# Four PSUM pairs shared by gate/up and down products in the last stage of a two-layer transformer kernel

## The chip, the cores and the metric

The kernel runs on one Trainium2 chip, the same program on all 8 cores. Two cores share one of the four sequences; each of them has half of the work of layer 1. The metric is the device time of the slowest core, in microseconds (us), as a median over runs. A difference of less than about 0.2% (2.2 us) can't be told from no change by a measurement of this kernel.

## The reference, cut to what matters

Two layers, each with attention and a feed-forward part, with a layer norm after each residual sum. The change lies in the last feed-forward part:

```python
# x: (4, 4096, 1024) float32
x = _layernorm(x + _L0_attn_ref(x, Wq, Wk, Wv, Wo))        # causal softmax attention, d_k = 128
x = _layernorm(x + _L0_ffn_ref(x, Wr, A, Bw))              # two of eight low-rank experts
x = _layernorm(x + _L1_attn_ref(x, mask, S_n, W_Q, W_K, W_V))   # retention with decay 0.99
x = _layernorm(x + _L1_ffn_ref(x, w_gate, w_up, w_down))

def _L1_ffn_ref(x, w_gate, w_up, w_down):      # int weights, hidden size 3072, scale 1/127
    gate = einsum('bsd,hd->bsh', x, w_gate / 127)
    up   = einsum('bsd,hd->bsh', x, w_up / 127)
    h = silu(gate) * up
    return einsum('bsh,dh->bsd', h, w_down / 127)
```

## The kernel before, in words

Each engine has one long program in an order written out by hand (`pe_prog`, `act_prog`, `dve_prog`, `pool_prog`, `sp_prog`), and the engines meet only in semaphores. The first part of the program (`for p in range(NP)`) interleaves both attentions and the expert layer. The last stage is the feed-forward part of layer 1. It is all that the change touches, and it begins when TensorE (PE) reaches line 661.

The last stage takes 2,048 tokens in four **blocks** of 512 (`q` = 0 to 3). Each block has two phases on PE:

- **Gate/up** (L661): for each of 24 hidden groups `h` (`NH` = 24, 128 hidden units each), 8 matmuls of 128x512 make the gate product in one PSUM bank, and 8 make the up product in another. A group is thus 16 matmuls. ScalarE (ACT, L814) takes silu of the gate bank, and VectorE (DVE, L1089) multiplies it with the up bank into the bf16 tile `hs[h]`.
- **Down** (L677): for each of 4 token tiles `j` and each half of the 1,024 outputs, 24 matmuls run over the hidden groups with the `hs` tiles as weights. One `j` is 48 matmuls. DVE adds the residual and takes statistics in `ln4` (L1005 evicts a bank, L1008 gathers statistics), ACT normalises in `ln4_act` (L835), and SyncE (SP, L1284) stores.

There are eight PSUM banks `pb[0]` to `pb[7]`. In the last stage before the change banks 0 to 3 are two pairs for gate/up, used in turn (`f % 2`, with `f` the running group number), and banks 4 to 7 are two pairs for the down product, used in turn as well. PE waits before a bank is used again:

```python
if f >= 2:                          # gate/up, L656 to L658
    t.wait_ge(gs_sb, f - 1)         # silu of group f-2 is done
    t.wait_ge(hs_sb, f - 1)         # product of group f-2 is done
if f >= 2:                          # down, here f = 4q + j
    t.wait_ge(y4_sb, 2 * (f - 1))   # both halves of down tile f-2 are evicted
```

silu goes to one of two tiles `gs` (the old `maskA` and `mid`), which is why ACT also waits for the product of group f-2 before it writes one.

Beside this work ACT and DVE make the input of the *next* block, the layer norm after the retention. `ln3_sum` (L984, L841 on DVE) adds an attention tile that SP loads from `od` (L1207) to a residual tile gathered by GpSimd (POOL), and takes statistics; `ln3_act` (L687, L690, L827 on ACT) makes the inverse deviation and normalises two tiles; SP transposes them into `x3T` (L1195). The table `LN3_H = ((20, 24), (8, 17), (8, 17))` sets at which group `h` of block 0, 1 and 2 the two pairs of tiles are treated: sums at `h` and `h+1`, and the normalising at `h+2` on ACT between two silus. An entry of 24 lies behind the last group. `ln4` of tiles 0, 1 and 2 of a block stands behind its groups and these sums in DVE's program, and `ln4` of tile 3 stands at the head of the next block's, ahead of its first product. `ln4` of the first two tiles of a block reuses the float32 buffers `yb` and so waits for the normalised tiles of the next block (`x3_sb`).

PE begins a block when the four transposes of its input have landed (`x3T_ld`).

Of the kernel before, what the change touches and what calls it, by code (L numbers as in the profile page):

```python
# [12 lines left out]
AF = mybir.ActivationFunctionType  # L13
# [6 lines left out]
INV127 = 1.0 / 127.0  # L20
# [4 lines left out]
NH = HID // 128  # L25
# [164 lines left out]
def r_order(end=NP):  # L190

    order = []
    for p in range(end):
        order += r_groups(p) + [("wo", 0, i // 2, i % 2) for i in range(8) if p == wo_at(0, i)]
    return order
# [26 lines left out]
def build_F():  # L222
# [25 lines left out]
    with contextlib.ExitStack() as st_:  # L248
# [4 lines left out]
        def at(off, n, dt=BF16):  # L253
            v = arena[:, off // 2:(off + n) // 2]
            return v if dt == BF16 else v.bitcast(dt)
# [25 lines left out]
        mid = at(o_mid, KB)  # L281
# [24 lines left out]
        yb = [at(o_y + 4 * KB * i, 4 * KB, F32) for i in range(2)]  # L306
# [3 lines left out]
        maskA = at(o_mask, KB)  # L310
# [18 lines left out]
        wg_s = [at(o, 2 * KB) for o in o_pair] + [at(o_acc, 2 * KB)]  # L329
        wu_s = [at(o + 2 * KB, 2 * KB) for o in o_pair] + [at(o_col, 2 * KB)]  # L330
        wg_s = [v.rearrange("p (c f) -> p c f", c=8) for v in wg_s]
        wu_s = [v.rearrange("p (c f) -> p c f", c=8) for v in wu_s]
        wd_blk = [at(o, 16 * KB).rearrange("p (c f) -> p c f", c=8) for o in (o_T, o_x2, o_M)]
        x3T = x2T
        hs = [at(o_qm + KB * h, KB) for h in range(NH)]
        gs = [maskA, mid]
        x3r = [at(o_ost + 2 * KB * i, 2 * KB) for i in range(2)]

        wr_s = e(nc.sbuf_tensor("wr_s", [128, 64], BF16))
# [28 lines left out]
        pb = [e(nc.psum_tensor(f"pb{i}", [128, 512], F32)) for i in range(8)]  # L368

        def sem(name):  # L370
            return e(nc.semaphore(name))
# [10 lines left out]
        r_ring = Ring(pb[5:8], [sem(f"r_mm{i}") for i in range(3)],  # L382
                      [sem(f"r_ev{i}") for i in range(3)], r_order(), len(r_order(RS_FREE)))
        m_ring = Ring(pb[3:5], [sem(f"m_mm{i}") for i in range(2)],
                      [sem(f"m_ev{i}") for i in range(2)], m_order())
# [6 lines left out]
        y4_sb, bn4, ln4_mv, ln4_rs, ln4_nb, y4_out = map(  # L392
            sem, ("y4_sb", "bn4", "ln4_mv", "ln4_rs", "ln4_nb", "y4_out"))
# [13 lines left out]
        gu_mm, gs_sb, hs_sb, dn_mm = map(sem, ("gu_mm", "gs_sb", "hs_sb", "dn_mm"))  # L407
        y_st = [sem(f"y_st{i}") for i in range(2)]

        def pe_prog(t):  # L410
# [238 lines left out]
            for q in range(4):  # L649
                for i in range(4):  # L650
                    t.wait_ge(x3T_ld[i], 16 * (q + 1))
                for h in range(NH):
                    f = NH * q + h
                    if q == 0:
                        t.wait_ge(ld_pair[h], 32 if h == NH - 1 else 16)
                    if f >= 2:  # L656
                        t.wait_ge(gs_sb, f - 1)
                        t.wait_ge(hs_sb, f - 1)  # L658
                    for wsb, bank in ((wg_s[h], pb[2 * (f % 2)]), (wu_s[h], pb[2 * (f % 2) + 1])):
                        for ch in range(NCH):  # L660
                            mm = t.matmul(bank[:], wsb[:, ch, :], x3T[q % 2][:, ch, :],  # L661
                                          start=(ch == 0), stop=(ch == 7))
                        mm.then_inc(gu_mm, 1)
                if q == 0:
                    r_ring.wait_emptied(t, *[("O", 7, c) for c in range(4)])
                for j in range(4):
                    f = 4 * q + j
                    if f >= 2:
                        t.wait_ge(y4_sb, 2 * (f - 1))
                    for half in range(2):  # L670
                        bank = pb[4 + 2 * (f % 2) + half]
                        for h in range(NH):
                            if j == 0 and half == 0:
                                t.wait_ge(hs_sb, NH * q + h + 1)
                                if q == 0 and h % 8 == 0:
                                    t.wait_ge(ld_wd[h // 8], 16)
                            mm = t.matmul(bank[:], hs[h][:, 128 * j:128 * (j + 1)],  # L677
                                          wd_blk[h // 8][:, h % 8, 512 * half:512 * (half + 1)],
                                          start=(h == 0), stop=(h == NH - 1))
                        mm.then_inc(dn_mm, 1)  # L680

        def act_prog(s):
# [60 lines left out]
            for p in range(NP):  # L743
# [5 lines left out]
                for k, j in steps_at(p):  # L749
# [5 lines left out]
                    if n >= first_step(NSUM) + 4:  # L755
                        s.wait_ge(acc_sb, n - 3 - first_step(NSUM))
                    s.activation(pt[n % 4][:, q0:512], pb[n % 2][:, q0:512], AF.Exp,  # L757
                                 scale=SCALE_QK).then_inc(ex_sb, 1)
# [46 lines left out]
            for q in range(4):  # L805
                if q:
                    ln4_act(s, rstd, 4 * q - 1)
                for h in range(NH + 3):
                    f = NH * q + h
                    if h < NH:  # L810
                        s.wait_ge(gu_mm, 2 * f + 1)
                        if f >= 2:
                            s.wait_ge(hs_sb, f - 1)
                        s.activation(gs[f % 2], pb[2 * (f % 2)][:], AF.Silu, scale=INV127).then_inc(gs_sb, 1)  # L814
                    for i in range(2):
                        if q < 3 and h == LN3_H[q][i] + 2:
                            ln3_act(s, rstd, q + 1, i)
                for j in range(3):
                    ln4_act(s, rstd, 4 * q + j)
            ln4_act(s, rstd, 15)  # L820

        def ln3_act(s, rstd, q, p):
            c = 2 * q + p + 1
            rstd(rs2[:], mv2[:, :, 1], ln3_mv, c, ln3_rs)
            s.wait_ge(ln3_nb, c)
            for i in range(2):
                s.activation(o_tile(4 * q + 2 * p + i), yb[i], AF.Identity, scale=rs2[:, i:i + 1],  # L827
                             bias=nb2[:, i:i + 1]).then_inc(x3_sb, 1)

        def ln4_act(s, rstd, f):  # L830
            b = f % 2
            rstd(rs4[:, b:b + 1], mv4[:, b, 1:2], ln4_mv, f + 1, ln4_rs)
            s.wait_ge(ln4_nb, f + 1)
            yt = yb[b][:, 0:512] if f == 15 else yb[b]
            s.activation(yt, yt, AF.Identity, scale=rs4[:, b:b + 1],  # L835
                         bias=nb4[:, b:b + 1]).then_inc(y4_out, 1)

        def dve_prog(v):
# [153 lines left out]
            def ln3_bias(q, p):  # L992
                neg_bias(nb2[:], mv2[:, :, 0], rs2[:], ln3_rs, 2 * q + p + 1, ln3_nb)

            def ln4(f):
                b = f % 2
                v.wait_ge(x3r_ld[b], 16 * (f // 2 + 1))
                if f % 4 < 2 and f < 12:
                    v.wait_ge(x3_sb, 4 * (f // 4 + 2))
                else:  # L1000
                    v.wait_ge(y_st[b], 16 * (f // 2))
                for half in range(2):
                    v.wait_ge(dn_mm, 2 * f + half + 1)
                    hf = slice(512 * half, 512 * (half + 1))
                    v.scalar_tensor_tensor(yb[b][:, hf], pb[4 + 2 * b + half][:], INV127,  # L1005
                                           x3r[b][:, hf], OP.mult, OP.add).then_inc(y4_sb, 1)
                    v.wait_ge(y4_sb, 2 * f + half + 1)
                    v.bn_stats(st4[:, b, 6 * half:6 * (half + 1)], yb[b][:, hf]).then_inc(bn4, 1)  # L1008
                v.wait_ge(bn4, 2 * f + 2)
                v.bn_aggr(mv4[:, b, :], st4[:, b, :]).then_inc(ln4_mv, 1)  # L1010
                neg_bias(nb4[:, b:b + 1], mv4[:, b, 0:1], rs4[:, b:b + 1], ln4_rs, f + 1, ln4_nb)
                if f == 15:
                    v.wait_ge(ln4_nb, 16)
                    v.tensor_scalar(yb[1][:, 512:1024], yb[1][:, 512:1024], rs4[:, 1:2], nb4[:, 1:2],
                                    OP.mult, OP.add).then_inc(y4_half, 1)
# [65 lines left out]
            for q in range(4):  # L1081
                if q:
                    ln4(4 * q - 1)
                for h in range(NH + 3):
                    f = NH * q + h
                    if h < NH:
                        v.wait_ge(gu_mm, 2 * f + 2)
                        v.wait_ge(gs_sb, f + 1)
                        v.scalar_tensor_tensor(hs[h], pb[2 * (f % 2) + 1][:], INV127, gs[f % 2], OP.mult,  # L1089
                                               OP.mult).then_inc(hs_sb, 1)  # L1090
                    for i in range(2):
                        if q < 3 and h in (LN3_H[q][i], LN3_H[q][i] + 1):
                            ln3_sum(4 * (q + 1) + 2 * i + h - LN3_H[q][i])
                        if q < 3 and h == LN3_H[q][i] + 2:
                            ln3_bias(q + 1, i)
                for j in range(3):
                    ln4(4 * q + j)
# [261 lines left out]
```

## Time and profile before

| | |
|---|---|
| time, median of 3 runs | 1098.08 us (1097.96 to 1098.19) |
| time of the profiled execution | 1094.77 us |
| its span on the slowest core (core 4) | 1093.2 us |
| spans of the eight cores | 1085.7 to 1093.2 us |
| mean granted TensorE clock of the eight cores | 0.981 to 0.984 |
| PE busy | 1015.2 us, 93% of the span |
| DVE, ACT, POOL busy | 484.3, 412.8, 47.6 us |
| chain that ended last | PE 75%, DVE 8%, issue 6%, DMA 5%, ACT 4% |
| of it gate/up matmuls (L661), down matmuls (L677) | 26%, 13% of the span |

### The profile page before, as it was taken

Reading aid. Unit: us, or ns where it says so; the run is one execution under the profiler, and the core shown is the slowest. Engines: PE = TensorE matmul, PEld = TensorE weight load, DVE = VectorE, ACT = ScalarE, POOL = GpSimd, SP = SyncE. Lnnn points to the kernel's source line nnn. Section 1 sums busy time; section 2 is a strip of 40 time slices with the busy share of each in tenths; the row PEclk is TensorE's granted clock in tenths of the full one; section 3 lists DMA queues with packets and bytes.
Section 4 is the critical chain, followed back from the end, with each engine's and each line's share of the span. In section 5 each row is a group of like instructions: output and inputs, shape, how many; then the busy total and the mean of one; then the engine's idle time right before and its main releaser. Section 6 shows DMA issues by size and latency. Waiting matters only on the chain.

```text
span 1093.2 us, 15977 instructions; the slowest of 8 cores (1085.7 to 1093.2 us)
## 1 busy us (share of the span) xinstructions
PE 1015.2 (93%) x5090; PEld 481.6 (44%) x5190; DVE 484.3 (44%) x890; ACT 412.8 (38%) x671; POOL 47.6 (4%) x68
## 2 busy tenths in 40 slices
PE   3779779899999999999999999999999999999997
PEld 1444334445444444444444444444444444444443
DVE  1151747695775869574462233423322323222123
ACT  2463265564654556545351113223312233221111
POOL 3002000000000000000203001000000000000000
PEclk9988979999999999999999999999999999999999
DMA  9968563814335644435869995313212031110001
GB/s 167 200 136 119 101 148 62 190 44 94 112 89 130 147 121 88 126 92 105 195 129 176 172 167 131 107 58 77 58 39 97 12 66 40 60 57 1 1 29 67
DMA packets 121874, 109.58 MB, mean 100 GB/s; under 512 B 80067, under 2 KB 96452, under 8 KB 121796
## 3 DMA queue, kind: packets, MB, share of 16 engines
q1 hardware_dynamic: 100596, 71.33, 24.9%
q0 software_dynamic: 21200, 37.24, 21.2%
q8 instruction: 45, 0.74, 0.3%
q14 instruction: 33, 0.27, 0.1%
HBM read 97.56 MB, written 25.17 MB: 112 GB/s over the span
## 4 chain that ended last, share of the span: by engine, by line
PE 75%; DVE 8%; issue 6%; DMA 5%; ACT 4%; DVEq 0%; SPq 0%; POOL 0%; ACTq 0%; another core or an unknown queue 0%; POOLq 0%
PE pb L661 26%; PE pb L677 13%; PE pb L581 10%; PE pb L603 4%; PE pb L613 4%; PE pb L588 3%; DMA arena<-xT 3%; PE pb L569 2%; DVE st L841 2%; PE pb L469 2%; PE pb L457 2%; DVE arena L938 2%; PE pb L608 2%; PE pb L595 1%; DMA arena<-x 1%
## 5 line engine op out<-in xcount | busy, mean ns | idle before, releaser
L661 PE MATMUL pb<-arena 128*128 128x512 bf16 x1506 | 331.7, 379 | 6.1 <-DVE arena L1089 4.2
L661 PEld LDWEIGHTS pb<-arena 128*128 128x128 bf16 x1536 | 149.7, 98 | 187.2 <-issue 7.8
L677 PE MATMUL pb<-arena 128*128 128x512 bf16 x752 | 167.4, 382 | 3.6 <-DVE arena L1005 2.7
L1089 DVE SCALAR_TENSOR_TENSOR arena<-pb,arena 128x512 bf16<-128x512 f32 x96 | 66.0, 691 | 233.8 <-PE pb L661 186.5
L814 ACT ACTIVATE arena<-pb 128x512 bf16<-128x512 f32 x96 | 56.6, 597 | 224.8 <-PE pb L661 219.0
L581 PE MATMUL pb<-arena 128*128 128x512 bf16 x498 | 121.6, 385 | 2.4 <-issue 1.8
L677 PEld LDWEIGHTS pb<-arena 128*128 128x128 bf16 x768 | 75.5, 98 | 94.9 <-issue 5.5
L841 DVE BATCH_NORM_STATS2 st<-arena 128x6 f32<-128x512 f32 x160 | 102.9, 685 | 10.7 <-DVE arena L956 3.2
L757 ACT ACTIVATE arena<-pb 128x512 bf16<-128x512 f32 (+2 forms) x144 | 78.9, 557 | 41.2 <-PE pb L457 30.9
L581 PEld LDWEIGHTS pb<-arena 128*128 128x128 bf16 x512 | 50.3, 99 | 62.4 <-issue 5.4
L1050 DVE TENSOR_TENSOR arena<-arena 128x512 f32<-128x512 f32 (+3 forms) x100 | 65.2, 652 | 26.0 <-ACT arena L757 24.9
L705 ACT ACTIVATE arena<-pb 128x512 bf16<-128x512 f32 x64 | 38.1, 595 | 89.5 <-PE pb L581 88.4
L1005 DVE SCALAR_TENSOR_TENSOR arena<-pb,arena 128x512 f32<-128x512 f32 x32 | 22.1, 690 | 88.9 <-PE pb L677 84.2
L588 PE MATMUL pb<-arena 128*128 128x512 bf16 x250 | 59.2, 379 | 0.3
L613 PE MATMUL pb<-arena 128*128 128x512 bf16 x220 | 56.8, 379 | 1.7 <-ACT arena L705 1.4
L687 ACT ACTIVATE rs<-mv,epsc 128x2 f32<-128x2 f32 (+3 forms) x49 | 14.3, 293 | 113.9 <-DVE mv L1010 89.8
L457 PE MATMUL pb<-arena 128*128 128x512 bf16 (+3 forms) x139 | 52.7, 379 | 4.9 <-ACT arena L757 2.9
L469 PE MATMUL pb<-arena 128*128 128x512 bf16 (+2 forms) x140 | 53.5, 382 | 3.1 <-ACT arena L764 1.4
L603 PE MATMUL pb<-arena 128*128 128x512 bf16 x218 | 52.1, 379 | 0.7 <-DVE arena L938 0.5
L938 DVE SCALAR_TENSOR_TENSOR arena<-pb,rinv,arena 128x512 f32<-128x512 f32 x64 | 47.1, 740 | 11.9 <-DMA arena<-x 7.2
L871 DVE SCALAR_TENSOR_TENSOR arena<-arena,pb 128x512 f32<-128x512 f32 x48 | 32.9, 686 | 41.6 <-PE pb L613 37.0
L956 DVE SCALAR_TENSOR_TENSOR arena<-arena,pb 128x512 f32<-128x512 bf16 x64 | 43.1, 679 | 13.9 <-PE pb L549 12.6
(126 smaller groups left out, 869.8 us busy)
## 6 DMA issues: line engine op xcount, KB each, us to landing
arena<-x SPq DMA_DIRECT2D x32, 512.0 KB, 5.7
arena<-wgu POOLq DMA_DIRECT2D x23, 512.0 KB, 14.8
x2d<-arena SPq DMA_DIRECT2D x32, 256.0 KB, 2.6
y<-arena SPq DMA_DIRECT2D x15, 512.0 KB, 2.9
arena<-xT POOLq DMA_DIRECT2D x7, 1024.0 KB, 24.6
arena<-wdT POOLq DMA_DIRECT2D x3, 2048.0 KB, 68.2
od<-arena SPq DMA_DIRECT2D x32, 128.0 KB, 1.9
arena<-od SPq DMA_DIRECT2D x16, 256.0 KB, 4.8
```

The lines of the kernel that those rows point to most:

```text
L457: mm = t.matmul(pb[n % 2][:, q0:512], KT[:, 128 * j:128 * (j + 1)], QT[k % 2][:, q0:512], start=True, stop=not diag)
L469: mm = t.matmul(pb[2][:, q0:512], V0[:, 128 * j:128 * (j + 1)], pt[n % 4][:, q0:512], start=(j == 0), stop=(j == 4 * k + 3))
L581: mm = t.matmul(bank[:], M_s[:, ch, 128 * m:128 * (m + 1)], x2T[n % 2][:, ch, :], start=(ch == 0), stop=(ch == 7))
L588: mm = t.matmul(bank[:], x2T[n % 2][:, ch, 128 * i:128 * (i + 1)], wv1_s[:, ch, :], start=(ch == 0), stop=(ch == 7))
L603: t.matmul(bank[:], Sp[:, ch, 128 * c:128 * (c + 1)], QmT[:, ch, :], start=(ch == 0), stop=False)
L613: mm = t.matmul(bank[:], x2[n % 2][i][:, 128 * m:128 * (m + 1)], Vp[i], start=(i == 0), stop=(i == 3))
L661: mm = t.matmul(bank[:], wsb[:, ch, :], x3T[q % 2][:, ch, :], start=(ch == 0), stop=(ch == 7))
L677: mm = t.matmul(bank[:], hs[h][:, 128 * j:128 * (j + 1)], wd_blk[h // 8][:, h % 8, 512 * half:512 * (half + 1)], start=(h == 0), stop=(h = ...
L757: s.activation(pt[n % 4][:, q0:512], pb[n % 2][:, q0:512], AF.Exp, scale=SCALE_QK).then_inc(ex_sb, 1)
L841: v.bn_stats(dst[:, 6 * h:6 * (h + 1)], src[:, 512 * h:512 * (h + 1)]).then_inc(seen, 1)
L938: ring.empties(v.scalar_tensor_tensor(dst, ring.bank(key)[:], rinv[:, 4 * (k % 4) + j:4 * (k % 4) + j + 1], dst, OP.mult, OP.add), key)
L1089: v.scalar_tensor_tensor(hs[h], pb[2 * (f % 2) + 1][:], INV127, gs[f % 2], OP.mult, OP.mult).then_inc(hs_sb, 1)
```

## The change

The eight banks become four pairs, `(0,1)`, `(2,3)`, `(4,5)`, `(6,7)`. Gate/up group `h` uses pair `h % 4`, and down tile `j` uses pair `j`. PE now waits for the product of group h-4 (from `h` = 4 on), for the eviction of down tile `h` of the block before (`h` below 4), and before down tile `j` for the product of group 20+j, the last one in that pair. In block 0 group 2 waits until the last users of banks 4 to 7 are evicted; this wait stood ahead of the first down tile. silu goes straight to `hs[h]`, and DVE multiplies it there in place; ACT no longer waits for DVE, and waits once a block for the down products that read the old `hs`. The order of instructions is the same on every engine; only banks, tiles and waits differ.

```diff
-        gs = [maskA, mid]
...
-                    if f >= 2:
-                        t.wait_ge(gs_sb, f - 1)
-                        t.wait_ge(hs_sb, f - 1)
-                    for wsb, bank in ((wg_s[h], pb[2 * (f % 2)]), (wu_s[h], pb[2 * (f % 2) + 1])):
+                    if h >= 4:
+                        t.wait_ge(hs_sb, f - 3)
+                    elif q:
+                        t.wait_ge(y4_sb, 2 * (4 * (q - 1) + h + 1))
+                    elif h == 2:
+                        m_ring.wait_emptied(t, ("bs", 7, 3, 0), ("bs", 7, 3, 1))
+                        r_ring.wait_emptied(t, *[("O", 7, c) for c in range(4)])
+                    for wsb, bank in ((wg_s[h], pb[2 * (h % 4)]), (wu_s[h], pb[2 * (h % 4) + 1])):
...
-                if q == 0:
-                    r_ring.wait_emptied(t, *[("O", 7, c) for c in range(4)])
                 for j in range(4):
-                    f = 4 * q + j
-                    if f >= 2:
-                        t.wait_ge(y4_sb, 2 * (f - 1))
+                    t.wait_ge(hs_sb, NH * q + 21 + j)
                     for half in range(2):
-                        bank = pb[4 + 2 * (f % 2) + half]
+                        bank = pb[2 * j + half]
...
-                        if f >= 2:
-                            s.wait_ge(hs_sb, f - 1)
-                        s.activation(gs[f % 2], pb[2 * (f % 2)][:], AF.Silu, scale=INV127).then_inc(gs_sb, 1)
+                        if q and h == 0:
+                            s.wait_ge(dn_mm, 8 * q)
+                        s.activation(hs[h], pb[2 * (h % 4)][:], AF.Silu, scale=INV127).then_inc(gs_sb, 1)
...
-                    v.scalar_tensor_tensor(yb[b][:, hf], pb[4 + 2 * b + half][:], INV127,
+                    v.scalar_tensor_tensor(yb[b][:, hf], pb[2 * (f % 4) + half][:], INV127,
...
-                        v.scalar_tensor_tensor(hs[h], pb[2 * (f % 2) + 1][:], INV127, gs[f % 2], OP.mult,
+                        v.scalar_tensor_tensor(hs[h], pb[2 * (h % 4) + 1][:], INV127, hs[h], OP.mult,
                                                OP.mult).then_inc(hs_sb, 1)
```

## Rows read from the trace of the kernel before

**Rows 1.** The page: busy us of each engine, share of the span, instructions.
```profile
PE 1015.2 (93%) x5090; PEld 481.6 (44%) x5190; DVE 484.3 (44%) x890; ACT 412.8 (38%) x671; POOL 47.6 (4%) x68
```

**Rows 2.** Spans and granted clock of the cores.
```profile
core 1: 1091.2 us, clock 0.982
...
core 3: 1091.5 us, clock 0.983
core 4: 1093.2 us, clock 0.981
...
core 7: 1092.4 us, clock 0.982
```

**Rows 3.** Timeline of PE in the last stage, core 4: start, us, what, [idle before].
```profile
578.65 83.04 PE L661 MATMUL pb<-arena 128*128 128x512 bf16 x376
661.53 20.88 PE L677 MATMUL pb<-arena 128*128 128x512 bf16 x94
685.12 22.57 PE L677 MATMUL pb<-arena 128*128 128x512 bf16 x94 [2.71 <-DVE arena L1005]
707.53 45.35 PE L661 MATMUL pb<-arena 128*128 128x512 bf16 x204
753.83 31.24 PE L661 MATMUL pb<-arena 128*128 128x512 bf16 x141 [0.96 <-DVE arena L1089]
786.38 7.07 PE L661 MATMUL pb<-arena 128*128 128x512 bf16 x32 [1.30 <-DVE arena L1089]
793.28 41.60 PE L677 MATMUL pb<-arena 128*128 128x512 bf16 x188
834.72 45.35 PE L661 MATMUL pb<-arena 128*128 128x512 bf16 x204
...
920.12 41.60 PE L677 MATMUL pb<-arena 128*128 128x512 bf16 x188
961.55 83.33 PE L661 MATMUL pb<-arena 128*128 128x512 bf16 x377
```

**Rows 4.** Timeline of DVE around the first two down evictions, core 4.
```profile
682.90 0.69 DVE L1005 SCALAR_TENSOR_TENSOR arena<-pb,arena 128x512 f32<-128x512 f32 x1 [2.64 <-ACT arena L827]
...
684.31 0.67 DVE L1005 SCALAR_TENSOR_TENSOR arena<-pb,arena 128x512 f32<-128x512 f32 x1
...
707.80 0.69 DVE L1005 SCALAR_TENSOR_TENSOR arena<-pb,arena 128x512 f32<-128x512 f32 x1 [3.69 <-PE pb L677]
```

**Rows 5.** Window of core 4 behind that stall: busy us and count of PE, PEld, DVE, ACT, POOL, clock.
```profile
684.00:692.00 8.00, 6.88 (x25) 2.81 (x26) 5.08 (x11) 2.89 (x6) 0.00 (x0) 0.79 0.65 182
```

**Rows 6.** Timeline of ACT in block 1, core 4, groups 11 and 12 at its end.
```profile
748.61 2.37 ACT L827 ACTIVATE arena<-arena,nb,rs 128x1024 bf16<-128x1024 f32 x2 [0.36 <-DVE nb L970]
...
752.30 1.09 ACT L814 ACTIVATE arena<-pb 128x512 bf16<-128x512 f32 x2
```

**Rows 7.** Timeline of DVE: late products in block 1, first of block 3, core 4.
```profile
753.00 1.29 DVE L1089 SCALAR_TENSOR_TENSOR arena<-pb,arena 128x512 bf16<-128x512 f32 x2 [4.48 <-ACT arena L814]
...
967.92 0.69 DVE L1089 SCALAR_TENSOR_TENSOR arena<-pb,arena 128x512 bf16<-128x512 f32 x1 [3.35 <-ACT arena L814]
```

**Rows 8.** Timeline of SP: the last transpose for block 1; its line's landing times.
```profile
683.99 1.30 SPq L1195 DMA_TRANSPOSE arena<-arena  x1
...
DMA to landing us min/median/max: 3.1/3.3/4.4
```

**Rows 9.** Timelines of PE on cores 1, 3 and 7 (two rows), last stage.
```profile
683.17 22.56 PE L677 MATMUL pb<-arena 128*128 128x512 bf16 x96 [2.08 <-DVE arena L1005]
...
685.12 20.88 PE L677 MATMUL pb<-arena 128*128 128x512 bf16 x96 [1.79 <-DVE arena L1005]
...
686.02 20.88 PE L677 MATMUL pb<-arena 128*128 128x512 bf16 x96 [1.60 <-DVE arena L1005]
...
785.59 7.07 PE L661 MATMUL pb<-arena 128*128 128x512 bf16 x32 [1.31 <-DVE arena L1089]
```

**Rows 10.** Window of core 4 over the rest of the stage behind the last stall.
```profile
920.00:1080.00 160.00, 159.08 (x727) 72.33 (x740) 39.25 (x67) 30.07 (x48) 0.00 (x0) 1.00 0.09 30
```

## The prediction

> **What bounds the kernel now.** I read four views in this order. First the page: PE is busy for 93% of the span [rows 1]: it is the bound, and ACT, DVE and the DMAs cost time only where PE stands still. Second, the timeline of PE through the last stage [rows 3]. In block 0 the gate/up phase is one unbroken stretch of 83.04 us, that is 24 groups of 3.46 us. A down phase without a stop takes 834.72 - 793.28 = 41.44 us. Against these two measures the other phases are longer:
>
> - down phase of block 0: 707.53 - 661.53 = 46.00 us, **4.56 us too long**. It holds a stop of 2.71 us ahead of tile 2 (96 of its 192 matmuls are done), released by DVE at L1005.
> - gate/up of block 1: 793.28 - 707.53 = 85.75 us. The unbroken phase measured in the same way, start to start, is 661.53 - 578.65 = 82.88 us, so this one is **2.87 us too long**. It holds stops of 0.96 and 1.30 us, released by DVE's product.
> - gate/up of block 2: 920.12 - 834.72 = 85.40 us, **2.52 us too long**, with two stops of the same kind.
> - gate/up of block 3: a stretch of 83.33 us against 83.04 us, **0.29 us too long**.
>
> The sum is 10.24 us on core 4. Third, what ACT and DVE do at the stops. In block 1 ACT normalises two tiles from 748.61 for 2.37 us and begins the next two silus, of groups 11 and 12, only at 752.30 [rows 6]; DVE waits 4.48 us for ACT and makes the product of group 11 from 753.00 to about 753.7 [rows 7]. PE could have begun group 13 at 707.53 + 13 x 3.455 = 752.4, or 752.7 with the 0.29 us that block 3 shows at a block's head, but it needs the pair of group 11 and begins at 753.83 [rows 3]. With two pairs, one group of PE time is all the delay that a product may have; the normalising between two silus takes more. At the stop of the down phase, DVE evicts the halves of tile 0 at 682.90 and 684.31 [rows 4]. The tile's first half was complete after 24 matmuls, at 661.53 + 24 x 0.216 = 666.7, some 16 us before, but `ln4` waits until the tiles of the next block are normalised (L827). PE wants tile 0's banks back for tile 2. Fourth, the window behind this stop: the mean granted clock is 0.79 over the 8 us from 684 to 692 [rows 5], a mix of 2.4 and 1.2 GHz, and 8 us at 0.79 lose 0.21 x 8 = 1.7 us. The same shows in the stretch behind the stop, 22.57 us against 20.88 for as many matmuls ahead of it [rows 3]. The 4.56 us are thus 2.71 of waiting, 1.69 of lower clock after it, and 0.16 of restart.
>
> **The change part by part.**
>
> *Gate/up on four pairs.* Group h waits for the product of group h-4 in place of h-2, so a product may come 2 x 3.46 = 6.9 us later than before. Block 1: the product of group 11 ends at about 753.7; PE asks for it at group 15, which begins at 707.53 + 15 x 3.455 = 759.4. That leaves 5.7 us in place of a miss. The late product of group 20 (it released PE at 786.38, [rows 3]) is asked for by down tile 0, which uses the same pair and begins two groups, 6.9 us, later, so the same 5 us or more are left. Block 2 has the same pattern with smaller stops. The 0.29 us at the head of a block come from the first product, which stands behind `ln4` of the last tile and a table load and begins at 967.92, 6.4 us into block 3 [rows 7]; group 2 no longer asks for it, group 4 does at 13.8 us. Gain: 2.87 + 2.52 + 0.29 = **5.68 us**, on each core: core 7 has the same stop of 1.31 us in block 1 [rows 9].
>
> *Down on four pairs.* Tile j waits for the product of group 20+j in place of the eviction of tile j-2. Tiles 0 to 3 never wait for `ln4` within a block. The stop of block 0 goes, and with it the lower clock that followed it. Gain on core 4: **4.56 us**. It is less elsewhere [rows 9]: on core 1 the stop is 2.08 us and the stretch behind it 22.56 us against 20.88 undisturbed, 2.08 + 1.68 + 0.16 = 3.92 us; cores 3 and 7 stop for 1.79 and 1.60 us with no slower stretch behind, 1.95 and 1.76 us.
>
> *New waits of PE.* Group h of blocks 1 to 3, h below 4, waits for the eviction of down tile h. The nearest is tile 3: its second half is evicted from 707.80, 0.27 us after the block begins, to 708.5 [rows 4]; group 3 begins 10.4 us into the block. That leaves 9.4 us. Tiles 0 to 2 were evicted earlier. Behind this wait in PE's program stands everything, but it does not bind. In block 0 group 2 waits for the last evictions of the retention; PE reaches it 6.9 us after its last product there, and an eviction by DVE takes 0.69 us. It costs nothing.
>
> *silu straight into `hs`, product in place.* As many instructions of the same shapes as before, all beside PE: two silus take 1.09 us [rows 6] and a product 0.69 us [rows 7]. If the product in place took 0.1 us more, it would eat 0.1 of more than 5 us. ACT loses its wait for DVE and gains one for the down products, which PE has issued ahead of the gate product that ACT waits for anyway: nothing.
>
> *What is late next.* With the down phase of block 0 shorter, block 1 begins at 703.0 on core 4. Its input: the last transpose is issued at 683.99 and lands at most 4.4 us later [rows 8], 14 us early. No instruction moves on any queue, SP's and POOL's included. After the last matmul the tail is the same.
>
> **The sum.** The slowest core changes. Core 4: 1093.2 - 10.24 = 1083.0. Core 1: 1091.2 - 5.68 - 3.92 = 1081.6. Core 3: 1091.5 - 5.68 - 1.95 = 1083.9. Core 7: 1092.4 - 5.68 - 1.76 = **1085.0** [rows 2, 9]. The span of the slowest falls by 8.2 us, the profiled execution's time from 1094.77 to 1086.6. The median of the runs shown, 1098.08, is 3.3 us above the profiled execution; nothing in the change acts on that part, so I take off the same 8.2 and come to **1089.8 us**. Bounds of the gain: 7.4 us if the slowest core of the timed runs has the small stop, 10.2 us if it has the large one.
>
> A rule that speaks against it: for a kernel whose matmuls waited on loads, the Trainium skill (TensorE: Matmul & The Clock Gate, on HAM oscillation in real kernels) reports that double buffering in PSUM gave no further gain; by that the sum would be 0. Here the stops are released by DVE, not by a DMA, so the rows speak for a gain.
>
> **The rivals.**
>
> - *The same, with a bigger gain (0.11).* In the timed runs the slowest core is one that stops long and runs slower after it. For: core 4 is the slowest here and is such a core [rows 2, 3]. Against: without the stop it is core 7 that ends last. Gain 10.2 us: 1087.9.
> - *Only the down phase gains (0.08).* The products are late for a longer time than one group shows, so that the stops come two groups later. For: each of ACT's detours is followed by two silus in a row. Against: after 753.00 DVE makes two products in 1.29 us [rows 7] and is level again. Then core 4 gives 1093.2 - 4.56 = 1088.6, core 7 gives 1090.6, a gain of 2.6: 1095.5.
> - *Nothing (0.05).* PE stands still at the same places for something that the wait for DVE hid, or ACT and DVE lose in the next groups what PE gains. Against: PE goes on at 753.83, 0.1 us after the product, and at 685.12, 0.1 us after the second eviction [rows 3, 4]. The time stays at 1098.1. The Trainium skill's sentence on double buffering, above, is this rival.
> - *Slower by the new coupling (0.02).* Gate/up of a block now needs the banks of the down tiles, so a late `ln4` stops PE at group 3, or earlier. It decides from an `ln4` that is 9.4 us later than in the rows. To end above the present time all three block starts must lose 8.2 / 3 = 2.7 us, so `ln4` must be 12.1 us late each time. At 15 us late: +3 x 5.6 - 8.2 = +8.6, 1106.7. For: `ln4` does wait for loads, for stores and for the next block's tiles. Against: even tile 0 of block 0, some 16 us late, is evicted at 685.0 [rows 4], 18 us before block 1 would begin.
> - *Slower by the clock (0.02).* Denser work brings the granted clock down. Every us of PE work at 1.2 GHz costs 0.5 us, so 16.4 us of it would eat the gain; 25 us of it end at 1089.8 + 12.5 = 1102.3. Against: core 4 is busy for 159.08 of 160 us at a clock of 1.00 with all eight cores in the same stage [rows 10]. The Trainium skill (the same page, what is said there on the peak-current limiter) holds that a die goes to 13/16 of its clock when three of its cores run dense matmuls. By that the 160 us would show 0.81, and they show 1.00: the trace does not agree.
>
> **How the numbers follow.** The forecast, all stops gone and core 7 or one like it the slowest, has 0.72. The likeliest time is 1089.8. The range has to hold 8 in 10: it takes the forecast and the bigger gain (0.83 together) with about 0.5 us for runs at the lower end, 1087.4, and at the upper end one slower stretch of 1.7 us that falls elsewhere plus some tenths of a stop that stays, 1092.4. Faster by over 0.2%: 0.72 + 0.11 + 0.08 = 0.91. Within 0.2% (2.2 us, about what can be told from no change): 0.05. Slower: 0.04.
>
> **What the profile after should show.** PE's timeline with no stop at all between the first gate/up matmul and the last down matmul; gate/up phases of 82.9 us and down phases of 41.4 us in all four blocks, 497.2 us together on every core; clock 1.00 throughout; silu and product still 0.60 and 0.69 us; ACT's wait at its table loads unchanged. DVE's products of groups 11 and 20 in block 1 still late by 4 to 5 us, with no stop of PE. A core with small stops, 7 or 3, as the slowest. It would prove wrong if PE stopped at the head of a block (L1005), if product or silu were longer, or if the clock fell behind 684 us without a stop ahead of it.

## The result, and the profile after

The changed kernel takes **1087.03 us** (median of six runs, 1086.02 to 1087.69) against 1098.24 us for the kernel before in the same runs. The ratio is **0.9898** (95% interval 0.9883 to 0.9913), a gain of 11.2 us. The prediction said faster, 1089.8 us, with a range from 1087.4: the direction is right, and the time lies 0.4 us below the range. In some executions the cores of one die, at times of both, ran at a lower granted clock, down to a mean of 0.81, and took up to 188 us longer; the ratios leave these out, and so do the times of the in-place edit and of the doubled load on the changed kernel, while the other medians are over all runs and would change by 0.2 us at most without them, by 0.7 us for the table.

The timeline of PE in the last stage, on core 7, the slowest after the change, answers to [rows 3] (start, us, what):

```profile
581.13 83.04 PE L664 MATMUL pb<-arena 128*128 128x512 bf16 x384
664.01 41.60 PE L676 MATMUL pb<-arena 128*128 128x512 bf16 x192
705.45 83.04 PE L664 MATMUL pb<-arena 128*128 128x512 bf16 x384
788.33 41.60 PE L676 MATMUL pb<-arena 128*128 128x512 bf16 x192
829.77 83.04 PE L664 MATMUL pb<-arena 128*128 128x512 bf16 x384
912.65 41.60 PE L676 MATMUL pb<-arena 128*128 128x512 bf16 x192
954.09 83.04 PE L664 MATMUL pb<-arena 128*128 128x512 bf16 x384
1036.97 41.60 PE L676 MATMUL pb<-arena 128*128 128x512 bf16 x192
```

Not one row has a wait in brackets. Every gate/up phase takes 82.88 us from start to start and every down phase 41.44 us, and so on all eight cores within 0.01 us. The window over the stage on this core shows a granted clock of 1.00, PE busy for 414.57 of 416 us:

```profile
664.00:1080.00 416.00, 414.57 (x1921) 187.75 (x1919) 125.80 (x212) 105.49 (x156) 7.57 (x8) 1.00 0.20 55
```

What was late before is as late as before; only PE no longer waits for it. DVE's timeline of the same core has the late products of groups 11 and 12 of block 1, as in [rows 7], and the first eviction of down tile 0 in block 0, which answers to [rows 4]:

```profile
750.62 1.29 DVE L1088 SCALAR_TENSOR_TENSOR arena<-pb,arena 128x512 bf16<-128x512 f32 x2 [4.48 <-ACT arena L813]
```

```profile
687.55 0.69 DVE L1004 SCALAR_TENSOR_TENSOR arena<-pb,arena 128x512 f32<-128x512 f32 x1 [2.64 <-ACT arena L826]
```

The wait of DVE for ACT is again 4.48 us. The second row is the important one. The down phase began at 664.01 here, so the eviction comes 23.54 us into it. In the profile before it came 682.90 - 661.53 = 21.37 us into it on core 4, and PE stopped for 2.71 us. An estimate from these figures: with the old wait this core would have stopped for 2.71 + 23.54 - 21.37 = 4.88 us, where the old profile showed 1.60 us on the same core. Over the eight cores the profile after has this distance between 21.2 and 24.5 us, which makes would-be stops of 2.5 to 5.8 us. The profile before, from which the prediction took its stops, had 1.60 to 2.71 us.

In that profile the old slowest core ended at 1093.2 us, and the new one ends at 1085.4 us:

```profile
core 2: 1085.0 us, clock 0.979
...
core 4: 1077.5 us, clock 0.986
...
core 7: 1085.4 us, clock 0.982
```

From profile to profile the gain is thus 1093.2 - 1085.4 = 7.8 us, near the 8.2 us of the sum. The runs gained 11.2 us. The profile after is of a typical execution (1087.06 us), the one before of an execution 3.3 us faster than the median. The experiments had to find these 3 us.

### The profile page after: what moved, and what is told of

Its sections match the earlier page's. It is cut to its first block, busy times and chain, and to the rows that moved or that the text cites. A ratio compares the mean times of both kernels' runs of the same rounds, so it can differ in the third digit from the quotient of the medians.

```text
span 1085.4 us, 15894 instructions; the slowest of 8 cores (1077.5 to 1085.4 us)
## 1 busy us (share of the span) xinstructions
PE 1019.2 (94%) x5190; PEld 482.2 (44%) x5190; DVE 484.0 (45%) x890; ACT 413.0 (38%) x671; POOL 47.6 (4%) x68
## 4 chain that ended last, share of the span: by engine, by line
PE 82%; DVE 6%; DMA 5%; issue 4%; ACT 2%; POOL 0%; SPq 0%; DVEq 0%; ACTq 0%; POOLq 0%
PE pb L664 31%; PE pb L676 15%; PE pb L580 10%; PE pb L602 4%; PE pb L612 4%; PE pb L587 3%; DMA arena<-xT 3%; DVE arena L937 2%; PE pb L468 2%; PE pb L456 2%; PE pb L568 2%; PE pb L417 2%; PE pb L607 2%; DVE st L840 2%; PE pb L594 1%
## 5 line engine op out<-in xcount | busy, mean ns | idle before, releaser
L840 DVE BATCH_NORM_STATS2 st<-arena 128x6 f32<-128x512 f32 x160 | 102.9, 685 | 10.7 <-DVE arena L955 3.2
L456 PE MATMUL pb<-arena 128*128 128x512 bf16 (+2 forms) x144 | 55.2, 383 | 4.3 <-ACT arena L756 3.2
L468 PE MATMUL pb<-arena 128*128 128x512 bf16 (+2 forms) x144 | 55.2, 383 | 1.5 <-ACT arena L763 1.4
## 6 DMA issues: line engine op xcount, KB each, us to landing
arena<-xT POOLq DMA_DIRECT2D x7, 1024.0 KB, 25.1
```

The costliest lines, as they stand in the source:

```text
L456: mm = t.matmul(pb[n % 2][:, q0:512], KT[:, 128 * j:128 * (j + 1)], QT[k % 2][:, q0:512], start=True, stop=not diag)
L468: mm = t.matmul(pb[2][:, q0:512], V0[:, 128 * j:128 * (j + 1)], pt[n % 4][:, q0:512], start=(j == 0), stop=(j == 4 * k + 3))
L840: v.bn_stats(dst[:, 6 * h:6 * (h + 1)], src[:, 512 * h:512 * (h + 1)]).then_inc(seen, 1)
```

## The experiments

Ten runs follow, two of them of the unchanged kernels. Two theories stood at the start. **Long stop**: the stop ahead of down tile 2 in block 0 varies from execution to execution, and the profile before had caught it short. **Early part**: the 3.3 us by which the timed runs stood above the profiled execution came from elsewhere.

**The kernel before, once more** (no edit).

> The kernel before once more, unchanged, for a second profile of it. The change gained 11.2 us in the timed runs where the sum from one profile gave 8.2. Theory (long stop): the stop ahead of down tile 2 in block 0 is set by loads, and the profile before caught it short (1.6 to 2.7 us); another execution shows it at 3 us or more on several cores, with a lower clock after it, and the slowest core's down phase of block 0 at 48 us or more. Rival (early part): the 3 us that the timed runs stand above the profiled one come from before the last stage; the stop is 1.6 to 2.7 us again on all cores. Both: gate/up phases of 82.9, 85.75, 85.4 and 83.2 us, time 1098.1.

Measured: 1097.69 us (ratio 1.0000, 0.9988 to 1.0012). The timeline of PE on its slowest core, core 6:

```profile
579.46 83.04 PE L661 MATMUL pb<-arena 128*128 128x512 bf16 x376
662.34 20.88 PE L677 MATMUL pb<-arena 128*128 128x512 bf16 x94
687.21 22.57 PE L677 MATMUL pb<-arena 128*128 128x512 bf16 x94 [3.98 <-DVE arena L1005]
709.61 45.35 PE L661 MATMUL pb<-arena 128*128 128x512 bf16 x204
755.91 31.24 PE L661 MATMUL pb<-arena 128*128 128x512 bf16 x141 [0.95 <-DVE arena L1089]
```

and DVE's on that core, with the sum of attention tile 7 ahead of the eviction:

```profile
677.12 1.23 DVE L984 TENSOR_TENSOR arena<-arena 128x1024 f32<-128x1024 bf16 x1 [3.47 <-DMA arena<-od]
...
684.98 0.69 DVE L1005 SCALAR_TENSOR_TENSOR arena<-pb,arena 128x512 f32<-128x512 f32 x1 [2.64 <-ACT arena L827]
```

The stops are 2.50 to 3.98 us on the eight cores, and the down phase of block 0 takes 45.57 to 48.09 us, 5.47 us too long in the mean of the cores, where the first profile has 3.30 us. All other phases are those of the first profile to a few hundredths. The expected figure of 48 us on the slowest core was 0.7 too high (47.27), but the stop does vary, as the first theory says. It is not the whole difference. The slowest core began the last stage at 579.46 us, where it was 578.65 in the first profile [rows 3], and it lost 11.52 us in the stage against 10.24. Of the 2.1 us between the two spans, 1.3 thus lie in the stop and the lower clock behind it, and 0.8 ahead of the stage; in the mean of the eight cores it is 2.2 and 1.6 us. The early part has a share too. The sum of the prediction worked anew from this profile: core 6 would end at 1095.3 - 5.68 - 5.83 = 1083.8 us, core 1 (1094.6 us, down phase 4.90 us too long) at 1084.0 us and last. The gain would be 1095.3 - 1084.0 = **11.3 us**, against 11.2 measured. That it agrees so well is luck in part: taken off this execution's own 1096.87 us, 11.3 gives 1085.6 us, 1.4 below what the changed kernel takes.

**Each old wait put back by itself.** The first edit, in the down phase:

```diff
                     t.wait_ge(hs_sb, NH * q + 21 + j)
+                    if 4 * q + j >= 2:
+                        t.wait_ge(y4_sb, 2 * (4 * q + j - 1))
```

> The changed kernel with the old wait of the down phase put back (tile j waits for the eviction of tile j-2), the banks left as they are. Long stop: 5 to 7 us slower than the changed kernel, 1092 to 1094; down phase of block 0 at 46 to 48 us on the slowest core, the other phases undisturbed. Early part: 1.8 to 4.6 us slower, 1089 to 1091.6.

Measured: 1093.64 us, ratio to the kernel before 0.9964 (0.9952 to 0.9977), 6.6 us above the changed kernel (which gave 1087.01 us on this chip too, below). The stop is back (core 0, the slowest):

```profile
688.74 22.57 PE L678 MATMUL pb<-arena 128*128 128x512 bf16 x94 [3.96 <-DVE arena L1006]
```

The down phases of block 0 take 45.90 to 48.48 us with stops of 2.76 to 4.61 us; all other phases are without a stop. The time is outside what the early part allows (at most 1091.6 us).

The second edit, in gate/up:

```diff
+                    if f >= 2:
+                        t.wait_ge(hs_sb, f - 1)
                     if h >= 4:
                         t.wait_ge(hs_sb, f - 3)
```

> The changed kernel with the old wait of the gate/up phase put back (group h waits for the product of group h-2), banks left as they are. Both theories: the head of blocks 1 to 3 loses 0.29 us, block 1 also 2.58 and block 2 also 2.23, 5.7 us in all on each core: 1092.7; down phases 41.4 us. If it is much more or less than 5.7, the gate/up term of the sum was the wrong one.

Measured: 1092.57 us, ratio 0.9953 (0.9940 to 0.9966), 5.5 us above the changed kernel. PE on core 5, the slowest:

```profile
750.84 31.24 PE L666 MATMUL pb<-arena 128*128 128x512 bf16 x144 [1.07 <-DVE arena L1090]
783.50 7.07 PE L666 MATMUL pb<-arena 128*128 128x512 bf16 x32 [1.42 <-DVE arena L1090]
```

On most cores PE loses 3.20, 2.85 and 0.40 us in blocks 1, 2 and 3, 6.45 us in all where the kernel before loses 5.68. Each stop is about 0.11 us longer in this form; PE passes a second wait behind the one that releases it, which is the likely reason and was not tried alone. The 5.5 us in time are near the term of 5.68 us and 0.95 less than PE loses here. The six runs lie between 1091.80 and 1093.97 us, so a difference of this size can't be assigned.

**Both put back.** The two edits together:

> The changed kernel with both old waits put back, banks left as they are. If these two waits are the whole of the change's effect, this is the kernel before again, up to 0.8 us more for the slightly longer stops that the gate wait showed (6.45 in place of 5.68 us a core): 1097.5 to 1098.8, and its loss against the changed kernel is the sum of the two single ones within 1.5 us. If the sharing of banks itself gained something, it stays clearly under 1097.

Measured: 1097.67 us, ratio 0.9998 (0.9987 to 1.0010), and 10.7 us above the changed kernel run beside it. The two single losses, 6.6 and 5.5 us, add to 12.1. Taken in the other order, the down wait costs 1097.67 - 1092.57 = 5.1 us where the gate wait is already back, and the gate wait 1097.67 - 1093.64 = 4.0 us where the down wait is. With the two waits back, the four shared pairs give nothing beyond the interval of about 1.4 us: within it, the waits are the whole effect.

**Only silu into `hs` and the product in place**, on the kernel before:

```diff
-                        if f >= 2:
-                            s.wait_ge(hs_sb, f - 1)
-                        s.activation(gs[f % 2], pb[2 * (f % 2)][:], AF.Silu, scale=INV127).then_inc(gs_sb, 1)
+                        if q and h == 0:
+                            s.wait_ge(dn_mm, 8 * q)
+                        s.activation(hs[h], pb[2 * (f % 2)][:], AF.Silu, scale=INV127).then_inc(gs_sb, 1)
```

> The kernel before with only silu written into hs and the product in place, pairs and the waits of TensorE as before. Both theories: within 0.5 us of the kernel before, 1098.1; silu 0.60 us and product 0.69 us as before; all five stops there. If ScalarE's wait for VectorE mattered, the stops of gate/up would be shorter by some tenths.

Measured: 1096.4 and 1097.2 us, against 1097.3 for the kernel before beside it; two runs, too few for an interval. The groups of its page:

```profile
L1088 DVE SCALAR_TENSOR_TENSOR arena<-pb,arena 128x512 bf16<-128x512 f32 x96 | 66.0, 691 | 233.8 <-PE pb L660 186.5
L813 ACT ACTIVATE arena<-pb 128x512 bf16<-128x512 f32 x96 | 56.5, 597 | 224.4 <-PE pb L660 218.8
```

691 and 597 ns, as before, and the gate/up stops are 0.95, 1.30 and 0.95 us again. ScalarE's wait for VectorE made no difference to the stops. One core of this profile stopped for 5.37 us in the down phase, the longest in an otherwise unchanged kernel.

**Three pairs for gate/up in place of four**, the fourth for down tile 0 (the bank of a group becomes `h % 3`, and the waits for the down tiles move with the pairs):

```diff
-                    if h >= 4:
-                        t.wait_ge(hs_sb, f - 3)
+                    if h >= 3:
+                        t.wait_ge(hs_sb, f - 2)
...
-                        bank = pb[2 * j + half]
+                        bank = pb[(6, 0, 2, 4)[j] + half]
```

> The changed kernel with three pairs for gate/up (group h on pair h mod 3, waiting for the product of group h-3) and the down tiles on pairs 3, 0, 1, 2. By the rows the latest product (group 11 of block 1) misses its group by 1.3 us at two pairs, and one more pair gives 3.46 us: no stop, all phases 82.9 and 41.4 us, 1087.0. Rival (a detour of ScalarE delays more than one product by more than a group): stops of up to 1 us remain in blocks 1 and 2, 1088 to 1089.

Measured: 1086.63 us, ratio 0.9895 (0.9879 to 0.9911), beside 1087.01 us for the changed kernel; all phases 82.88 and 41.44 us on all cores. The delay of a product is less than two groups, as the rows said, and the fourth pair buys nothing that can be seen here.

**The changed kernel once more**, beside the last two:

> The changed kernel unchanged, on the same chip as the others of this call: 1086 to 1088, no stop in the last stage. The first eviction of down tile 0 in block 0 comes 21 to 24.5 us after the down phase begins, as in the first profile of it, so that the old wait would have stopped TensorE for 2.5 to 5.8 us.

Measured: 1087.01 us, ratio 0.9900 (0.9883 to 0.9917), no stop. The first eviction comes 20.8 to 25.1 us into the down phase: a wider spread than expected, up to a would-be stop of 6.4 us.

**The table.** Does the stop end when the tiles of block 1 are normalised?

```diff
-LN3_H = ((20, 24), (8, 17), (8, 17))
+LN3_H = ((13, 20), (8, 17), (8, 17))
```

> The kernel before with one number pair changed: the input tiles of block 1 are summed at groups 13 and 20 of block 0 in place of 20 and 24, banks and waits as before. Theory (the stop of the down phase is the chain of sums, transposes and loads behind the tiles of block 1, and ends when they are normalised): the down phase of block 0 falls to 41.4 us on every core; the gate/up phase of block 0 takes 1 to 3 us of stops like those of blocks 1 and 2, so the time is 2.5 to 5 us under the kernel before, 1093 to 1095. Rival (tile 0 is evicted late for another reason, as its residual load): the stop stays at 2.5 us or more and the time at 1097.7 or above.

Measured: 1110.60 us, 12 us slower than before (ratio 1.0121, 1.0099 to 1.0143). Neither expectation came true. PE and DVE on the slowest core, core 6:

```profile
671.76 0.59 PE L661 MATMUL pb<-arena 128*128 128x512 bf16 x1 [11.10 <-DVE arena L1089]
672.57 4.16 PE L661 MATMUL pb<-arena 128*128 128x512 bf16 x14 [0.22 <-issue]
676.57 5.13 PE L677 MATMUL pb<-arena 128*128 128x512 bf16 x23
684.49 35.73 PE L677 MATMUL pb<-arena 128*128 128x512 bf16 x154 [2.80 <-DVE arena L1089]
```

```profile
668.41 1.22 DVE L984 TENSOR_TENSOR arena<-arena 128x1024 f32<-128x1024 bf16 x1 [13.79 <-DMA arena<-x2d,gidx_s]
```

DVE stands for 13.79 us before the sum of tile 6, waiting for the residual that POOL gathers, and the products queue behind it. The gather stands behind the down weights in POOL's program, which the kernel before issues from 581 us on and whose loads land 68 us after their issue at the median. On this core POOL issued the gather at 631.23 us; the gathers took up to 37.0 us to land, where the kernel before has 3.8 to 8.2, and from 620 to 675 us POOL's queue took 86% of the DMA engines' time. That the weights hold the gather back fits these figures and was not tried alone. The second stop has another releaser than before: a product, not the eviction of tile 0, which is no longer in the way. This says that the sums cannot be moved this far forward while the gathered residual lands so late, and leaves the question of the stop's end to the next pair.

**One load made twice**, on the kernel before and on the changed one:

```diff
+                if f == 7:
+                    s.dma_start(out=o_tile(f), in_=od[128 * cb:128 * (cb + 1), 1024 * q:1024 * (q + 1)]
+                                ).then_inc(o_twice, 16)
+                    s.wait_ge(o_twice, 16)
                 s.dma_start(out=o_tile(f), in_=od[128 * cb:128 * (cb + 1), 1024 * q:1024 * (q + 1)]
```

> The kernel before, with the load of attention tile 7 (the second of the two that the sums behind group 24 of block 0 wait for) made twice, one after the other. Theory (the stop in the down phase ends a fixed time, 10.8 us less the lead, after the sum of tile 7 begins, and that sum waits for this load): the sum begins 3.5 to 4.5 us later, the stop grows by as much on every core, to 5.5 to 8.5 us, and the time by 3.5 to 6, to 1101.5 to 1104, the part above 4 from a longer lower clock. Rival (the stop is set by the residual load of the down tile or by the store of the tile): the stop stays at 1.6 to 4 us and the time at 1098.

Measured: 1101.39 us, ratio 1.0039 (1.0025 to 1.0052). PE on the slowest core, core 3, then DVE there:

```profile
662.97 20.88 PE L678 MATMUL pb<-arena 128*128 128x512 bf16 x96
690.05 22.67 PE L678 MATMUL pb<-arena 128*128 128x512 bf16 x96 [6.20 <-DVE arena L1006]
```

```profile
679.96 1.23 DVE L985 TENSOR_TENSOR arena<-arena 128x1024 f32<-128x1024 bf16 x1 [6.58 <-DMA arena<-od]
...
687.83 0.69 DVE L1006 SCALAR_TENSOR_TENSOR arena<-pb,arena 128x512 f32<-128x512 f32 x1 [2.64 <-ACT arena L828]
```

The stops are 6.20 to 8.54 us, 7.34 in the mean of the cores against 3.29 in the second profile of the kernel before: 4.05 us more for one more load, and within the expected 5.5 to 8.5 us but for 0.04; the time came out 0.1 us under the expected 1101.5. The sum of tile 7 begins 679.96 - 662.97 = 16.99 us into the down phase and PE stops for 6.20 us; in the kernel before it begins 677.12 - 662.34 = 14.78 us into it and PE stops for 3.98 us. The difference of the two is 10.8 us both times, and it is 10.79 to 10.81 us on all eight cores of this profile, of both profiles of the kernel before, of the in-place edit and of the down wait put back. So the stop is the start of that sum, counted from the head of the down phase, less 10.8 us, and what comes between is fixed: sum, statistics, deviation, normalising, two evictions. The second load delays everything behind it in SP's program as well, but the sum is released by this load, and the stop keeps its distance to the sum.

> The changed kernel with the same doubled load. Theory (the change has taken this chain off TensorE's path, with some 18 us to spare): no stop, phases of 82.9 and 41.4 us, 1087.0 as without the doubled load. Rival (the delay comes back at the head of block 1, as its transposes or the evictions of the down tiles are late): a stop at the head of block 1 and a time of 1088 or more.

Measured: 1086.88 us over three runs, ratio 0.9900 (0.9878 to 0.9923), all phases 82.88 and 41.44 us. DVE and PE on the slowest core, core 6:

```profile
690.20 0.69 DVE L1005 SCALAR_TENSOR_TENSOR arena<-pb,arena 128x512 f32<-128x512 f32 x1 [2.64 <-ACT arena L827]
```

```profile
664.26 41.60 PE L677 MATMUL pb<-arena 128*128 128x512 bf16 x192
705.70 83.04 PE L665 MATMUL pb<-arena 128*128 128x512 bf16 x384
```

The eviction comes 25.94 us into the down phase, which would have been a stop of 7.3 us, and block 1 begins without a wait. What costs 4 us before costs nothing that can be seen after.

## Why the prediction was right or wrong

- *The mechanism.* Right. All five stops, the 0.29 us at the head of a block and the lower clock behind the long stop are gone, no new wait came, and putting the two waits back undoes the gain within 1.4 us.
- *The gate/up term, 5.68 us on each core.* Right in the profile, phase by phase. In time its wait is worth 5.5 us put back alone and 4.0 us on top of the down wait.
- *The down term, 1.76 to 4.56 us.* **Mis-sized.** It was taken from stops of 1.60 to 2.71 us in one execution, and with the change of the slowest core it gives 8.2 - 5.68 = 2.5 us of the sum. In time its wait is worth 6.6 us put back alone and 5.1 us on top of the gate wait. The second profile has stops of 2.50 to 3.98 us and a loss of 4.13 to 6.65 us a core.
- *"Nothing in the change acts on that part."* **This is the step that failed.** The 3.3 us by which the timed median stood above the profiled execution were set aside as foreign to the change. The down wait that the change removes costs the timed runs 2.6 to 4.1 us more than the sum took for it, and that covers the missing 3 us. Of the 3.3 us themselves the second profile, 2.1 us longer than the first, has 1.3 in the longer stop and 0.8 ahead of the stage; the remaining 1.2 us no profile shows.
- *The slowest core.* It was forecast to be core 7 or 3 at 1085.0 us; it was core 7 at 1085.4 us. That agreement hid the error, since the profile after had to be set against a typical execution before, not against the fastest seen.
- *The rivals.* The bigger gain (1087.9 us) came nearest, and its 10.2 us are still short of 11.2. Its condition, a slowest core that stops long and runs slower after, holds for core 6 of the second profile (a stop of 3.98 us, 5.83 us lost), though two cores there lost over 6.5 us and did not end last.
- *The range.* Its lower end let the gain reach 10.2 us and 0.5 more, the largest loss seen on one core of one profile. That took an observed value as the bound of one that differs between executions.
- *The costs at nothing.* The product in place and silu into `hs`: nothing to be seen. The new coupling: tile 3 is evicted by 706.41 us on core 7 and group 3 begins at 715.8, the 9.4 us of the prediction. Tile 0 is evicted by 689.6 us there, 15.8 us before block 1, where the prediction had 18, and 14.9 us before on the nearest core; with the doubled load 10 us are left on the nearest core.
- *The two rules.* The Trainium skill (TensorE: Matmul & The Clock Gate, on HAM oscillation in real kernels) reports that double buffering in PSUM gave one kernel no further gain, and this does not carry over to stops that come from an evicting engine. Here four pairs in place of two took off 1.0%. The lower clock that the Trainium skill (the same page, on the peak-current limiter) foresees for dense matmuls on three cores of a die did not come in the profiled execution: the trace shows 1.00 for 416 us, with all eight cores in this stage.

What stays open is why the chain of store, transpose and load takes longer in one execution than in another. The runs show that the stop grows one for one with the time at which the sum behind this chain begins, not what slows the chain.

## What to carry to other kernels

A wait on the bank of a *different* product couples the matmuls to whatever the evicting engine has in front of it. Look for the latest eviction or product in the stage, count it in groups of PE time, and give the ring that many banks and one more; three pairs were enough here. Where such a stop hangs on a DMA, one profile gives one draw of its length: if the profiled execution is faster than the median of the runs, look whether the stop can be what differs before setting the difference aside.

## What the runs showed of the hardware

The loss behind a stop is not in proportion to it. Two cores of the first profile stopped for 2.01 us each (core 0, then core 2):

```profile
679.28 20.88 PE L677 MATMUL pb<-arena 128*128 128x512 bf16 x96 [2.01 <-DVE arena L1005]
...
678.99 22.57 PE L677 MATMUL pb<-arena 128*128 128x512 bf16 x94 [2.01 <-DVE arena L1005]
```

Core 0 lost 0.17 us more than the stop, core 2 lost 1.85 us more. A stop of 5.37 us cost 1.71 us more, one of 3.79 us on core 4 of the second profile 2.86 us more; the window from 680 to 692 us there has a mean granted clock of 0.72, a mix of 2.4 and 1.2 GHz:

```profile
680.00:692.00 12.00, 8.92 (x29) 3.47 (x30) 6.77 (x13) 4.16 (x7) 0.00 (x0) 0.72 0.62 175
```

With a second semaphore wait that PE meets behind the one that releases it, the gate/up stops were about 0.11 us longer (1.06 against 0.95 us, 1.41 against 1.30 us); that the wait itself is the cause was not tried alone.
